# Attention scores as 32-row TensorE tiles straight from the split q and k, with single PSUM banks around them

### What is the reference?

```python
h = relu(layernorm(x));  x = x + gat(h, adj)
h = relu(layernorm(x));  x = x + attention(h, adj)      # the change acts here
h = relu(layernorm(x));  x = x + gru(h, adj)            # 3 steps
h = relu(layernorm(x));  x = x + conv(h, adj)

# attention: x is (64 graphs, 128 nodes, 256 features), 8 heads of 32
q, k, v = h @ Wq + bq, h @ Wk + bk, h @ Wv + bv
scores = einsum('bqhd,bkhd->bhqk', q, k) / sqrt(32) + (1 - adj) * -1e9
out = einsum('bhqk,bkhd->bqhd', softmax(scores), v) @ Wo + bo
```

### Which lines change?

The stacks and their DMAs go. A head's scores are now three accumulating matmuls of 32 rows, with `tile_position` at the row where the head lies in q and k. Heads that lie at different rows write to different PSUM banks, four in all. q and k are double-buffered. With four banks for scores, the front part and the turned probabilities have one bank each: `turn_half(1)` comes after the scores and waits until half 0 has been read, and the second half of each front part waits until the first has been read. One signal tells that all eight heads' scores are ready, and the scores wait until both halves of the graph before have been read.

```diff
-        qT = sb("qT", [P, 2, CHUNKS, TOKENS], F16)
-        kT = sb("kT", [P, 2, CHUNKS, TOKENS], F16)
-
-        stack_q = [sb(f"stack_q{j}", [3 * HEAD, HEADS, TOKENS], F16) for j in range(2)]
-        stack_k = [sb(f"stack_k{j}", [3 * HEAD, HEADS, TOKENS], F16) for j in range(2)]
+        qT = [sb(f"qT{j}", [P, 2, CHUNKS, TOKENS], F16) for j in range(2)]
+        kT = [sb(f"kT{j}", [P, 2, CHUNKS, TOKENS], F16) for j in range(2)]
...
-        score_ps = ps("score_ps", [P, HEADS, NODES])
-        probT_ps = ps("probT_ps", [P, HEADS, NODES])
+        score_ps = ps("score_ps", [P, 4, 4, NODES])
+        probT_ps = ps("probT_ps", [P, 4, NODES])
         mix_ps = ps("mix_ps", [P, HEADS, HEAD + 1])
         out_ps = ps("out_ps", [P, FEATURES])
-        front_ps = ps("front_ps", [P, CHUNKS, TOKENS])
+        front_ps = ps("front_ps", [P, TOKENS])
 
...
-        @block.sync
-        def _(sp):
-            def stack(dst, src, part, places, ready):
-
-                for i in places:
-                    heads = dst[i * HEAD:(i + 1) * HEAD, :, :].rearrange("p (c q) t -> p q c t", c=CHUNKS)
-                    for q in range(P // HEAD):
-                        sp.dma_start(heads[:, q], src[q * HEAD:(q + 1) * HEAD, part, :, :]).then_inc(ready, 16)
-
-            def body(front, now, b, stats, norm):
-                if front is None:
-                    return
-                f, part = front
-                if part == 0:
-                    sp.wait_ge(q_full_ready, (f.index + 1) * CHUNKS)
-                    if f.exists(2):
-                        sp.wait_ge(scores_ready, (f.index - 1) * GROUP * 2)
-                    stack(stack_q[f.parity], qT, HI, (0, 1), q_stacked[f.parity])
-                    sp.wait_ge(q_lo, (f.index + 1) * CHUNKS)
-                    stack(stack_q[f.parity], qT, LO, (2,), q_stacked[f.parity])
-                if part == 1:
-                    sp.wait_ge(k_full_ready, (f.index + 1) * CHUNKS)
-                    stack(stack_k[f.parity], kT, HI, (0, 2), k_stacked[f.parity])
-                    sp.wait_ge(k_lo, (f.index + 1) * CHUNKS)
-                    stack(stack_k[f.parity], kT, LO, (1,), k_stacked[f.parity])
-
-            pipeline(sp, body)
-
...
-                    dve.wait_ge(scores_ready, n * 2 + (h + 1))
-                    dve.scalar_tensor_tensor(score[b % 2][:, half(h), :], score_ps[:, half(h), :], scale,
+                    dve.wait_ge(scores_ready, n + 1)
+                    dve.scalar_tensor_tensor(score[b % 2][:, half(h), :], score_ps[:, :, h, :], scale,
                                              k.mask_bias[:].broadcast_to([P, 4, NODES]), ALU.mult,
                                              ALU.add).then_inc(masked, 1)
...
-                    if part in (0, 1) and f.exists(1):
-
-                        stacked = (q_stacked, k_stacked)[part]
-                        act.wait_ge(stacked[f.before().parity], f.before().same * STACK_DMAS)
+                    if part in (0, 1) and f.exists(2):
+
...
-                    product(pe, front_ps[:, h, :], lambda a, i: k.w[:, a, slot + i, h * P:(h + 1) * P],
+                    if h == 1:
+                        pe.wait_ge((q_full_ready, k_full_ready)[part], g * CHUNKS + 1)
+                    product(pe, front_ps[:], lambda a, i: k.w[:, a, slot + i, h * P:(h + 1) * P],
                             lambda m, i: hT[:, m, i, :]).then_inc(ready, 1)
                 if part == 2:
                     pe.wait_ge(k_full_ready, (g + 1) * CHUNKS)
+                    if h == 1:
+                        pe.wait_ge(v_full_ready, g * 2 + 1)
                     for b in (2 * h, 2 * h + 1):
-                        last = product(pe, front_ps[:, h, (b % 2) * FEATURES:(b % 2 + 1) * FEATURES],
+                        last = product(pe, front_ps[:, (b % 2) * FEATURES:(b % 2 + 1) * FEATURES],
                                        lambda a, c: hT[:, a, c, nodes(b)], lambda m, c: k.w[:, m, SPLIT["v"] + c, :])
                     last.then_inc(v_ready, 1)
                 if part == 3:
                     pe.wait_ge(normed_ready, (g + 1) * GROUP)
                     pe.wait_ge(v_full_ready, g * 2)
+                    if h == 1:
+                        pe.wait_ge(hT_lo, g * CHUNKS + 1)
                     for b in range(GROUP):
-                        last = pe.transpose(front_ps[:, h, nodes(b)], normed[:, b, h * P:(h + 1) * P], k.identity[:])
+                        last = pe.transpose(front_ps[:, nodes(b)], normed[:, b, h * P:(h + 1) * P], k.identity[:])
                     last.then_inc(turned, 1)
 
             def body(front, now, b, stats, norm):
-                n = newest(now, b, 2)
-                if n is not None:
-                    for h in range(HEADS):
-                        if h % 4 == 0:
-                            pe.wait_ge(prob_ready, n * 2 + (h // 4 + 1))
-                            if there_is(newest(now, b, 3)):
-                                pe.wait_ge(probT_lo, (n - 1) * 2 + (h // 4 + 1))
-                        last = pe.transpose(probT_ps[:, h, :], prob[b % 2][:, h, :], k.identity[:])
-                        if h % 4 == 3:
-                            last.then_inc(prob_turned, 1)
+                def turn_half(half):
+                    n = newest(now, b, 2)
+                    if n is None:
+                        return
+                    pe.wait_ge(prob_ready, n * 2 + (half + 1))
+                    if half == 1 or there_is(newest(now, b, 3)):
+                        pe.wait_ge(probT_lo, n * 2 + half)
+                    for h in range(4):
+                        last = pe.transpose(probT_ps[:, h, :], prob[b % 2][:, 4 * half + h, :], k.identity[:])
+                    last.then_inc(prob_turned, 1)
+
+                turn_half(0)
                 if front is not None and front[1] < 3:
                     front_half(*front, 0)
                 n = newest(now, b, 0)
                 if n is not None:
 
                     if b == 0:
-                        pe.wait_ge(q_stacked[now.parity], now.same * STACK_DMAS)
-                        pe.wait_ge(k_stacked[now.parity], now.same * STACK_DMAS)
-                    for h in range(HEADS):
-                        if h % 4 == 0 and there_is(newest(now, b, 1)):
-                            pe.wait_ge(masked, (n - 1) * 2 + (h // 4 + 1))
-                        last = pe.matmul(score_ps[:, h, :], stack_q[now.parity][:, h, nodes(b)],
-                                         stack_k[now.parity][:, h, nodes(b)], start=True, stop=True)
-                        if h % 4 == 3:
-                            last.then_inc(scores_ready, 1)
+                        pe.wait_ge(q_lo, (now.index + 1) * CHUNKS)
+                        pe.wait_ge(k_lo, (now.index + 1) * CHUNKS)
+                    if there_is(newest(now, b, 1)):
+                        pe.wait_ge(masked, n * 2)
+                    for c in range(CHUNKS):
+                        for m, (a, z) in enumerate(PARTS):
+                            for i in range(4):
+                                rows = slice(i * HEAD, (i + 1) * HEAD)
+                                last = pe.matmul(score_ps[:, i, c, :], qT[now.parity][rows, a, c, nodes(b)],
+                                                 kT[now.parity][rows, z, c, nodes(b)], start=m == 0, stop=m == len(PARTS) - 1,
+                                                 tile_position=(i * HEAD, 0))
+                    last.then_inc(scores_ready, 1)
+                turn_half(1)
                 n = newest(now, b, 3)
                 if n is not None:
                     pe.wait_ge(mixed_ready, n + 1)
```

More of the change, by code:

```diff
@@ L625, in attention_layer @@
         ones_ready = sem("att_ones_ready")
-        q_stacked = [sem(f"att_q_stacked{j}") for j in range(2)]
-        k_stacked = [sem(f"att_k_stacked{j}") for j in range(2)]
         scores_ready = sem("att_scores_ready")
@@ L647, in attention_layer @@
         scale = 1.0 / float(HEAD) ** 0.5
-        STACK_DMAS = 3 * (P // HEAD) * 16
         def half(j):
@@ L749, in body @@
                         dve.wait_ge(probT_hi, turning * 2 + (h + 1))
-                        dve.tensor_tensor(probT[:, LO, half(h), :], probT_ps[:, half(h), :], probT[:, HI, half(h), :],
+                        dve.tensor_tensor(probT[:, LO, half(h), :], probT_ps[:], probT[:, HI, half(h), :],
                                           ALU.subtract).then_inc(probT_lo, 1)
@@ L761, in body @@
                         dve.wait_ge(hT_hi, front[0].index * CHUNKS + (c + 1))
-                        dve.scalar_tensor_tensor(hT[:, LO, c, :], front_ps[:, c, :], 0.0, hT[:, HI, c, :], ALU.max,
+                        dve.scalar_tensor_tensor(hT[:, LO, c, :], front_ps[:], 0.0, hT[:, HI, c, :], ALU.max,
                                                  ALU.subtract).then_inc(hT_lo, 1)
@@ L805, in body @@
                     if part in (0, 1):
```

(23 more changed lines are left out.)

### What did one profiled run look like?

How to read it: one execution, slowest core, us unless ns; L and a number is a source line. 1 busy time by engine, 2 the same in 40 slices (tenths; PEclk the granted TensorE clock), 3 DMA queues, 4 the chain that set the end, 5 groups by cost and what they waited for, 6 DMA issues and landing times. The chain is left out here.

```text
span 1487.4 us, 30065 instructions
## 1 busy us (share of the span) xinstructions
PE 1266.8 (85%) x10150; PEld 803.0 (54%) x10150; DVE 1138.7 (77%) x2198; ACT 893.5 (60%) x1611; POOL 694.8 (47%) x747
## 2 busy tenths in 40 slices
PE   0776774688989989859999999999999999999476
PEld 0555652467767676644454555545455555554465
DVE  6788984398898988876776777778676777865897
ACT  1676763688888888744545545454544545454574
POOL 3365765689999999842212121221212122110585
PEclk9998997899999999979999999999999999999799
DMA  4420000323223232201211212121211111120022
GB/s 143 132 71 0 0 1 1 75 66 76 66 61 78 58 76 62 67 6 38 43 33 40 38 34 42 28 42 28 42 32 39 36 34 37 34 41 17 29 99 99
DMA packets 156457, 72.29 MB, mean 49 GB/s; under 512 B 111472, under 2 KB 156272, under 8 KB 156400
## 3 DMA queue, kind: packets, MB, share of 16 engines
q1 hardware_dynamic: 156400, 71.56, 20.2%
HBM read 12.79 MB, written 8.39 MB: 14 GB/s over the span
## 5 line engine op out<-in xcount | busy, mean ns | idle before, releaser
L60 PE MATMUL gru_gate_ps<-gru_aT,w_split 128*128 128x512 f16 x1152 | 256.5, 379 | 0.0
L60 PEld LDWEIGHTS gru_gate_ps<-gru_aT,w_split 128*128 128x128 f16 x1152 | 112.7, 98 | 135.9
L1242 POOL TENSOR_TENSOR gru_hT<-gru_h,gru_hT 128x512 f16<-128x512 f32 x64 | 73.9, 1155 | 239.0 <-ACT gru_hT L1285 239.0
L1316 ACT ACTIVATE gru_new<-gru_mix_ps,bias_h 128x512 f32<-128x512 f32 x96 | 66.0, 687 | 194.9 <-PE gru_mix_ps L60 194.9
L1188 DVE SCALAR_TENSOR_TENSOR gru_r<-gru_r,gru_h 128x512 f32<-128x512 f32 x96 | 68.2, 711 | 111.6 <-ACT gru_r L1292 111.6
L798 POOL TENSOR_TENSOR att_score<-att_score,att_row_max 128x512 f32<-128x512 f32 x128 | 133.1, 1042 | 41.8 <-DVE att_row_max L744 41.7
L1249 POOL TENSOR_TENSOR gru_h<-gru_hT 128x512 f32<-128x512 f16 x32 | 44.4, 1408 | 217.1 <-DMA gru_hT<-gru_rows 217.1
L60 PE MATMUL gru_gate_ps<-gru_hT,w_split 128*128 128x512 f16 x576 | 133.0, 381 | 0.5 <-DMA gru_hT<-gru_rows 0.5
L60 PE MATMUL gru_mix_ps<-gru_aT,w_split 128*128 128x512 f16 x576 | 132.1, 379 | 0.0
L60 PE MATMUL gru_mix_ps<-gru_rh,w_split 128*128 128x512 f16 x576 | 132.1, 379 | 0.0
L1168 DVE SCALAR_TENSOR_TENSOR gru_new<-gru_z,gru_new 128x512 f32<-128x512 f32 x96 | 66.1, 688 | 78.8 <-ACT gru_new L1316 78.8
(11 more groups left out here) (158 smaller groups left out, 3023.3 us busy)
## 6 DMA issues: line engine op xcount, KB each, us to landing
att_stack_q<-att_qT SPq DMA_DIRECT2D x192, 64.0 KB, 2.0
att_stack_k<-att_kT SPq DMA_DIRECT2D x192, 64.0 KB, 2.0
x_res<-in_x SPq DMA_DIRECT2D x16, 512.0 KB, 3.6
out<-x_res SPq DMA_DIRECT2D x16, 512.0 KB, 2.9
raw_weights<-in_weights SPq DMA_DIRECT2D x1, 3328.0 KB, 15.1
gru_rows<-gru_hT SPq DMA_TRANSPOSE x128, 2.4
gru_hT<-gru_rows SPq DMA_TRANSPOSE x64, 2.4
rows<-in_rows SPq DMA_DIRECT2D x1, 512.0 KB, 4.2
```

The lines of the kernel that those rows point to most:

```text
L60: last = pe.matmul(out, stationary(a, c), moving(b, c), start=start and c == 0 and n == 0, stop=stop and c == chunks - 1 and n == len(PART ...
L1242: pool.tensor_tensor(s.st.hT[:, LO, c, :], s.st.h[(s.t + 1) % 2][:, c, :], s.st.hT[:, HI, c, :], ALU.subtract).then_inc(h_lo, 1)
L1316: act.activation(new[:, c, :], mix_ps[:, c, :], ACT.Tanh, scale=0.5 ** s.t, bias=k.bias_h[:, c:c + 1]).then_inc(new_ready, 1)
```

### How long did it take before?

| | |
|---|---|
| median of 3 runs | 1494.02 us (1491.87 to 1495.24) |
| profiled execution, own time | 1489.17 us |
| its span | 1487.4 us |
| busy: PE, DVE, ACT, POOL | 1266.8, 1138.7, 893.5, 694.8 us |
| DMA of the stacks | 192 for q, 192 for k |
| exp (L877), mean of one | 659 ns |
| low part of the turned probabilities (L750), mean of one | 683 ns |
| mix products (into att_mix_ps), 300 to 540 us | 984 in 31.1 us |
| output products (into att_out_ps from w_split), 300 to 540 us | 246 in 33.4 us |

### Did it help?

Slower: a run takes 14.5% more time than it did.

The changed kernel took 1708.7 us (median of 4 runs, 1708.52 to 1713.07), the kernel before 1492.94 us beside it: a ratio of 1.145, with a 95% interval of 1.1426 to 1.1474. It is slower by 215.8 us. The profiled executions differ by 1706.9 - 1487.4 = 219.5 us of span.

A forecast was written before the change was run, and what follows sets the result against it. The prediction took a PE-ACT chain through single banks to bound the attention step: mean 9.15 us, 3.3 over today, +195 us over some 59 steps, plus 16 for clock or serial scores, making 1705 us, range 1645 to 1770.

The forecast's parts named there:

- What bounds the stage: Attention stage: no engine is far ahead, each busy 43.74 to 46.64 us in 50, so any shared new wait lengthens the step.
- The DMAs are almost nothing: Attention stage: removing 384 DMAs saves almost nothing; their landing cost the score products 1.9 us idle in 240 us.
- The scores cost about what they did: Attention stage, PE: 24 short score products cost about today's 0.61 us a step, up to 1.8 us if serial.
- The length of the chain: Attention stage, PE and ACT: single banks make one chain of 9.2 us, 9.4 with handoffs; mean step 9.15 us.
- The lower clock: Attention stage, PE busy about two thirds: lower clock or serial scores may add up to 60 us; 16 put in.
- the sign: Whole kernel: the change makes it slower, chance 0.95; same 0.02, faster 0.03.
- One chain or two: Attention stage: one PE-ACT chain through both single banks, ending at the front bank, 3.3 us a step over today.
- The other side: Attention stage: lookahead hides bank waits, POOL's own work sets about 5.4 us a step, some 1465 us; faster 0.03.

### Why the forecast came true, and where its sum was off

The forecast was 1705 us, 1645 to 1770, and 1708.7 us was measured. The main cause is the one it named: with one PSUM bank for the front part and one for the turned probabilities, PE and ACT wait for each other in a loop. The kernel before, with only the second bank of these two taken away (and half 1 of the probabilities turned behind the scores, as one bank asks) and its stacks and score products kept, took 1704.7 us, +211.5 of the +215.8 us.

- **What bounds the stage.** Before, all four engines were busy 44 to 47 us in 50, on different graphs side by side. After, they are busy 28 to 35. ACT still does some 5 us of work in a step; the step went from 5.73 to 9.04 us by waiting. This part held.
- **The DMAs are almost nothing.** Held as far as it was tried: with the stacks and their DMAs kept, the single-bank kernel was as slow as the changed one. What the DMAs cost where two banks are kept, beyond the 1.9 us of idle time in the trace of before, no run shows.
- **The scores cost about what they did.** Held: 24 products of 32 rows took 0.51 us in the timeline, where 8 of 96 rows took 0.61. In the trace of the changed kernel, for the graph whose scores start at 401.52 us, they start in six groups of four: the four within 12 ns, and a group some 56 ns after the one before it (67 ns from the first to the second). The wide products of before also start 55 to 60 ns apart, so a group of four takes the room of one wide product. The 76 ns that the forecast took for the pace of a wide product is 0.61 us divided by 8, and holds the latency of the last one; one after another, 24 would have taken 23 x 56 + 218 ns = 1.5 us and not 1.8. The Trainium skill, "TensorE: Matmul & The Clock Gate", section "Part 3: Packing small matmuls", says that products in different row groups run at the same time; the trace agrees, with four starts within 12 ns. The price paid for this here is four banks for the scores in place of two, and one less for each of two other tiles. "TensorEngine Tiling (Array Packing)", "Gotcha 1: PSUM Pressure", in the Trainium skill, says that row tiles of different rows write to different PSUM banks; no run here puts two of them into one.
- **The length of the chain.** Over-sized. The forecast summed 9.2 us for a step of q or k, 9.4 with handoffs, and took 9.15 as the mean of all steps with a front part. It was measured with PE at the full clock, in the changed kernel with 20 products that nobody reads (fillers) put into PE's wait ahead of the second front half. There the 57 steps with a front part took 8.69 us as a mean. Four of them in a row, from 490.84 us on, took 9.39 (q), 8.76 (k), 8.53 (v) and 8.12 us (turned h). From start to start of each link in the step of k, in us:

| link | forecast | measured |
|---|---|---|
| half 0 turned | 0.52 | 0.44 |
| first front half | 1.47 | 1.39 |
| scores, and the wait for half 0's low part | 0.61 | 0.51 + 0.51 |
| half 1 turned, until ACT starts | 0.52 | 0.67 |
| ACT: copy, exp, copy of mixedT | 0.61, 0.66, 0.39 | 0.48, 0.53, 0.26 |
| two evictions, until PE starts | 1.38 | 1.42 |
| second front half | 1.47 | 1.29 |
| mix | 0.76 | 0.61 |
| output product | 0.82 | 0.65 |

  The forecast added up busy times, and the tail of each instruction or group overlaps the start of the next on the same engine. In the other direction it left out the wait for DVE: half 1 may be turned only when DVE has made the low part of half 0, and that comes later than the scores, by 0.51 us in this step, 1.22 in that of q (which is why q alone came near its sum), and 0.9 as a mean (26.5 us in 29 steps).
- **The lower clock.** Under-sized. The forecast put in 16 us, about 0.3 us a step. The granted clock of the stage was 0.85 as a mean, between the two levels of 1.2 and 2.4 GHz, with PE busy 173 of 250 us and waits of some 2.5 us in each step. The fillers brought it to 1.00 and the kernel from 1708.7 to 1672.0 us, so it was worth at least 37 us. "TensorE: Matmul & The Clock Gate", "Part 1: The HAM clock gate", in the Trainium skill, says that the engine is throttled by default and activity releases it; the trace agrees, at 0.85 without the fillers and 1.00 with them.
- **What made the total land so near.** In part luck. In the 57 steps with a front part the kernel lost 57 x (9.33 - 5.83) = 199 us, where 211 were forecast (195 for the waits of 59 steps, 16 for the clock). Two errors in it nearly cancelled: a chain some 0.5 us a step too long, and a clock priced at less than half of what it cost. Most of the other 20 us of the span's 219.5 were not in the sum: the first of these steps starts 8.5 us later (296.19 against 287.69), and the six steps behind them, which have no front part, take 6.8 us each in place of 5.2. In these only the probabilities' bank makes a wait; with the second bank of the probabilities alone taken away they took 6.9 us. The mechanism and the sign were right.
- **One chain or two.** The forecast told the loss as one chain that ends at the front bank. With the front's second bank alone taken away the kernel took 1572.7 us (+79.4, one run), with that of the probabilities alone 1606.8 us (+113.6); together 193 us of the 211.5 that both cost. The second loss needs no front bank: ACT waits 2.5 us a step for PE to turn half 1, and PE waits for ACT's copy and DVE's low part of half 0. In the changed kernel the two waits stand one behind the other, since ACT reaches the eviction of the front bank only after the copy of half 1.
- **The other side.** The case against was that the engines' lookahead hides the waits and POOL's own work, about 5.4 us a step, sets the pace. It did not: POOL's work fills 147.80 of 250 us, so it sets nothing any more.

Not tried: the 32-row scores with two banks for the front part or the probabilities, as that needs nine or ten banks where both kernels use eight. What the tiles would be worth in a kernel that still looks ahead stays open.

### What carries over to other kernels?

Before a second bank is given up, walk the queues of the engines that write and read it: the wait costs not one eviction but everything that stands in the reader's queue ahead of that eviction, and everything in the writer's queue behind the wait. When a chain is summed from a profile, take start-to-start times from the timeline where it has them, since busy times overlap. And count what a waiting PE loses in clock: here it was about a sixth of the loss.

### What did the runs show of the hardware that was not expected?

Added work made the kernel faster, by more than the 16 us that the forecast had put in for the lower clock: 20 products of 240 columns in a wait of some 2.5 us, whose result nobody reads, took 36.7 us off 1708.7 by raising the granted clock of the stage from 0.85 to 1.00. And 24 accumulating score products in four row groups took less time (0.51 us) than 8 that used 96 rows each (0.61 us): four of the short ones start within 12 ns, and the next four 56 ns later, which is the spacing of single wide ones.
